# Turning normed tiles by transposing transfers instead of TensorE transposes in a feed-forward, attention, feed-forward block

**Profiler page.** One profiled execution on the slowest core, in us unless ns is written; L12 is line 12 of the kernel. 1 busy time (PEld: TensorE's weight loads), 2 busy tenths in 40 slices (PEclk: granted clock), 3 DMA queues, 4 the chain that ended last, 5 costly groups with the idle time before them and its releaser, 6 DMA issues.

```text
span 1882.5 us, 36562 instructions; the slowest of 8 cores (1866.1 to 1882.5 us)
## 1 busy us (share of the span) xinstructions
PE 1817.3 (97%) x14060; PEld 1201.9 (64%) x14116; DVE 814.3 (43%) x1514; ACT 477.8 (25%) x1083; POOL 94.9 (5%) x137
## 2 busy tenths in 40 slices
PE   4999999998999999999999999999999999999998
PEld 3866665555677777767677777765444465576556
DVE  4037457425454545545454545544113334143421
ACT  2322431211232323333232333331000021233121
POOL 2001021000000000000000000000000000010000
PEclk9999999999999999999999999999999999999999
DMA  9916235299940220404040310464970563032111
GB/s 212 184 56 210 96 121 160 76 67 149 207 81 11 45 44 13 75 12 80 8 81 11 52 38 18 96 159 160 259 264 27 109 116 135 10 126 90 68 59 54
DMA packets 78539, 180.69 MB, mean 96 GB/s; under 512 B 39200, under 2 KB 55584, under 8 KB 63904
## 3 DMA queue, kind: packets, MB, share of 16 engines
q0 software_dynamic: 12912, 86.02, 23.4%
q1 hardware_dynamic: 63552, 86.52, 16.2%
q10 hardware_dynamic: 1904, 5.81, 1.0%
HBM read 168.93 MB, written 59.24 MB: 121 GB/s over the span
## 4 chain that ended last, share of the span: by engine, by line
PE 88%; DMA 5%; SPq 3%; DVE 2%; ACT 1%; issue 1%; POOL 0%; DVEq 0%; ACTq 0%; POOLq 0%
PE R L704 25%; PE R L373 21%; PE R L694 13%; PE R L960 10%; PE R L425 5%; PE R L457 5%; SPq L102 3%; PE pS L793 3%; PE pL L820 2%; PE R L835 2%; PE pS L283 2%; DMA Ob<-od 2%; DMA W1a<-w 2%; DVE lnb L299 1%; DMA y<-Xc 1%
## 5 line engine op out<-in xcount | busy, mean ns | idle before, releaser
L373 PE MATMUL R<-xnTa,W1a 128*128 128x384 bf16 (+2 forms) x2048 | 253.2, 284 | 16.6 <-DMA W1a<-w 8.3
L704 PE MATMUL R<-xn2T,wkS 128*128 128x384 bf16 (+1 forms) x1536 | 253.7, 319 | 4.8 <-DMA xn2T<-xn2d 4.8
L694 PE MATMUL R<-wvS,xn2T 128*128 128x256 bf16 x2176 | 257.2, 273 | 0.0
L704 PE MATMUL R<-xn2T,wqS 128*128 128x384 bf16 (+1 forms) x1536 | 238.3, 309 | 0.0
L802 ACT ACTIVATE Praw<-pS,att 128x384 f32<-128x384 f32 (+1 forms) x256 | 146.9, 574 | 340.1 <-DVE att L799 328.0
L373 PE MATMUL R<-xnTc,W1c 128*128 128x384 bf16 (+1 forms) x1536 | 231.0, 309 | 0.0
L960 PE MATMUL R<-Wo,Ob 128*128 128x512 bf16 x1001 | 223.0, 381 | 4.4 <-DMA Ob<-od 3.2
L694 PEld LDWEIGHTS R<-wvS,xn2T 128*128 128x128 bf16 x2176 | 206.6, 98 | 30.0 <-issue 7.8
L373 PEld LDWEIGHTS R<-xnTa,W1a 128*128 128x128 bf16 x2048 | 177.3, 100 | 72.3 <-issue 17.9
L704 PEld LDWEIGHTS R<-xn2T,wkS 128*128 128x128 bf16 x1536 | 146.6, 98 | 93.8 <-issue 18.3
L704 PEld LDWEIGHTS R<-xn2T,wqS 128*128 128x128 bf16 x1536 | 146.0, 98 | 79.4 <-issue 11.8
(11 more groups left out here) (76 smaller groups left out, 1500.5 us busy)
## 6 DMA issues: line engine op xcount, KB each, us to landing
x1d<-Xa SPq DMA_DIRECT2D x16, 1024.0 KB, 4.2
y<-Xc SPq DMA_DIRECT2D x16, 1024.0 KB, 4.0
Xa<-x POOLq DMA_DIRECT2D x10, 1024.0 KB, 9.0
xn2d<-xna SPq DMA_DIRECT2D x17, 512.0 KB, 5.7
W1a<-w POOLq DMA_DIRECT2D x16, 512.0 KB, 43.1
wkS<-wk POOLq DMA_DIRECT2D x8, 1024.0 KB, 10.7
wqS<-wq POOLq DMA_DIRECT2D x8, 1024.0 KB, 16.8
wvS<-wv POOLq DMA_DIRECT2D x8, 1024.0 KB, 21.2
```

Source lines behind the costliest of these rows:

```text
L373: tok = p.mm(lambda en, c=c: en.matmul(bank[:, 0:w], slot[:, off + c * 128: off + (c + 1) * 128], view(self.xnT, place * D + c * 128, (D, ...
L694: tok = p.mm(lambda e, c=c, o=o: e.matmul(bank[:, 0:256], xn2T[:, o:o + 128], wvS[s][:, c * 256:(c + 1) * 256], start=(c == 0), stop=(c == ...
L704: tok = p.mm(lambda e, c=c: e.matmul(bank[:, 0:w], wS[:, c * 256 + k * 128: c * 256 + (k + 1) * 128], view(xn2T, a * D + c * 128, (D, n), ...
```

**Starting point.**

- time, median of 3 runs: 1876.09 us (1875.85 to 1878.85)
- profiled execution: time: 1884.21 us
- profiled execution: span of the slowest core (4): 1882.5 us
- spans of the 8 cores: 1866.1 to 1882.5 us
- TensorE matmul busy: 1817.3 us, 97%
- TensorE weight load / VectorE / ScalarE / GpSimd busy: 64% / 43% / 25% / 5%
- chain that ended last: TensorE 88%, DMA 5%, SyncE's queue 3%
- mean granted TensorE clock, core 4: 0.995 of full speed

**Computes.**

```python
def _L0_ffn_ref(x, U, V, W1, b1, W2, b2):        # D=2048, K=8, R=64
    h = jax.nn.relu(jnp.einsum('bsd,de->bse', x, W1) + b1)
    alpha = jax.nn.softmax(jnp.einsum('bse,ek->bsk', h, W2) + b2, axis=-1)
    vx = jnp.einsum('krd,bsd->bskr', V, x)
    uvx = jnp.einsum('kdr,bskr->bskd', U, vx)
    return jnp.einsum('bsk,bskd->bsd', alpha, uvx)

x = hidden_states                                 # (4, 4096, 2048) f32
x = x + 0.5 * ffn(layernorm(x))
x = x + attention(layernorm(x))                   # 16 heads of 128, block-banded mask
x = x + 0.5 * ffn(layernorm(x))
```

**Change tried.** In the first layer, tiles 5 to 16 are turned by one transposing transfer each, from the buffer of the normed tile straight to its place in `xnTa`; tiles 0 to 4 stay on TensorE. In the last layer all tiles are turned so, except 8 to 10, whose turns stand between the output pieces of the attention. SyncE issues the transfers, and the buffer of the normed tile is given back when the transfer has landed. In the second block of the first layer the W1 pieces of tile 7 now all come behind those of tiles 5 and 6; the hooks keep their numbers.

```diff
+        def turn_dma(self, sem, b, tok, dst, place, tokens):
+
+            end = p.dma_turn(sem, view(dst, place * D, (128, 16), (1, 128)), b[:, :], tok, *tokens)
+            self.xn.give(b, end)
+            return end
+
@@ def ln1_turn(t):
-        xnT_tok[t] = norm.turn(*norm_b[t], xnTa, place[t],
-                               [first.v_done[place[t]]] if t in before else [])
+        free = [first.v_done[place[t]]] if t in before else []
+        if t < 5:
+            xnT_tok[t] = norm.turn(*norm_b[t], xnTa, place[t], free)
+        else:
+            xnT_tok[t] = norm.turn_dma(S(f"tx{place[t]}"), *norm_b[t], xnTa, place[t], free)
@@ second block of the first layer
-    items = [(0, e) for e in range(14)] + [(1, e) for e in range(14)]
-    items += [(s, e) for e in (14, 15) for s in (0, 1)]
+    items = [(s, e) for s in (0, 1) for e in range(16)]
@@ def ln3_turn(t):
-        xnTc_tok[t] = norm_c.turn(*norm_c_b[t], xnTc, place_c[t], [v_done_c.get(place_c[t])])
+        free = [v_done_c.get(place_c[t])]
+        if 8 <= t < 11:
+            xnTc_tok[t] = norm_c.turn(*norm_c_b[t], xnTc, place_c[t], free)
+        else:
+            xnTc_tok[t] = norm_c.turn_dma(S(f"tc{place_c[t]}"), *norm_c_b[t], xnTc, place_c[t], free)
```

**Predicted.** TensorE was taken to set the time in both feed-forward layers. 25 turns x 0.91 = 22.8 us, plus 4, less 3, gave about 24 us less some contention: 1876 - 24 = 1852 us, between 1840 and 1870.

**Effect.** The edit saved 1.0% of the run time.

The time is 1857.25 us (median; 1854.25 to 1860.13) against 1876.09 us before (1875.85 to 1878.85): the ratio of the means is 0.9895 (95% interval 0.9871 to 0.9919), so about 19.7 us less (1876.9 x 0.0105). The forecast was 1852 us, in a range of 1840 to 1870.

A forecast was written before the change was run, and what follows sets the result against it.

The forecast's parts named there:

- 13 x 0.91 = 11.8 us: Last layer: 13 of 16 tile turns leave TensorE, each giving back its 0.91 us of transposes on the path.
- about 4 us for tile 14: Last layer: the turn's 2.19 us wait for its norm, its slow transposes and the slow matmuls behind it go away.
- 12 x 0.91 us: First layer: the turns of tiles 5 to 16 leave TensorE, each giving back 0.91 us on the path.
- the wait for tile 7's transfer: First layer, second block: landing after 7.5 us leaves TensorE idle about 3 us, giving back about 3 us of gain.
- The strongest case for a slower kernel: Slow transfers miss the next block's W1: some 5 us of waits in each of nine blocks, about 1895 us; slower 0.13.

**Why the prediction was right, and where a term was off.**

The time fell by 19.7 us to 1857.25 us; the prediction had said 24, to 1852. The main cause of the 19.7 us is that the turns left TensorE's queue. A turn brings the values of a normed tile along the partitions. Each had put 16 transposes, 0.91 us, between two W1 products that TensorE could otherwise have run back to back.

**Last layer: right.** The prediction counted 13 x 0.91 = 11.8 us, and about 4 us for tile 14, whose turn had waited 2.19 us for its norm and had run slowly, with the matmuls behind it. With the last layer's turns alone moved, the kernel took 0.9921 of the time before, 14.8 us less, against a predicted 15.8. The layer shrank to 346.5 us on every core, from 358.1 to 360.1 us where TensorE does the turns and hardly waits (the run with the first layer's turns alone moved), and from up to 364.6 us where it waited longest for that norm (3.8 us). That ScalarE lost 50 copies is not the cause: in the last layer of before TensorE had no wait for such a copy, and 358.1 less 11.8 is 346.3.

**First layer: the net was right, its make-up was not, so that it came out was luck.** The prediction counted 12 x 0.91 us less 3 us given back at tile 7 (the last tile of the second block, turned shortly before its W1), about 8 us. With the first layer's turns alone moved the gain was 9 us. But this is a small remainder of a larger gain. On the five undisturbed cores of the change the layer shrank by 16 to 19 us, from 315.3 to 317.2 down to 297.8 to 299.7. Two things were not counted. Three turns between V and U had each held TensorE for another 0.9 us until ScalarE had copied a half out, 2.7 us in all. And the second block's W1, which the sum left about as it was (three turns less, 3 us more of waiting), went from 54.1 to 56.1 us down to 48.2 to 50.0 on these cores, about 6 us. The prediction charged the 3 us in full, though the wait of 1.95 us that stood there went away, and it left out that the granted clock had been 0.54 behind that wait, where two W1 pieces took 1.87 and 1.53 us instead of 1.05.

**The term that was mis-sized is the wait for tile 7's transfer.** The prediction took one landing time, 7.5 us, the median of the transfers from memory at the attention's start, and concluded an idle time of about 3 us on every core. In the change's profiled execution the transfer landed after 5.2 to 5.6 us on six cores and the wait was 0.9 to 1.4 us; on two it landed after 10.1 and 12.8 us, the wait was 5.8 and 8.5 us, and TensorE then ran the next pieces at the lower granted clock (1.87 us instead of 1.05). The time is that of the slowest of eight cores, so the slow landings count and the median does not. With tile 7 turned on TensorE again, in the old order of W1 pieces, the wait was 2.0 us on all cores and the time 0.9846 of before, against 0.9895 with the change. What made some of the landings late was not tested. The transfer comes while loads of two tiles and a store are under way, and the DMA share is 1.1 on the late core; on a core where it landed after 5.4 us the share is as high, so the share alone does not explain it.

**A second loss was not forecast at all.** On one core TensorE stopped for 9.5 us in the middle of a product that waited for no one, at the start of the attention, while three transposing transfers that the kernel had before as well took 47.4 us to issue. It is not the new transfers that cause it: with 21 of the 25 left out, one core stopped for 14.0 us. The traces point to a lack of instructions, though no run tested it. The stops of 9.5, 7.8, 14.0 and 1.4 us, in four kernels (the change, and the ones with the first layer's turns alone moved, with the 21 transfers left out and with tile 7 on TensorE), all begin after exactly 6,075 of TensorE's records in the trace, though the last kernel has 32 instructions more ahead of the place where the others stopped. Three end 1.3 to 1.5 us after a packet of 16 KiB in an instruction queue has arrived; the one of 14.0 us ends 5.5 us after such a packet, which took 8.3 us instead of the 0.9 us of the other three. And the change moved the arrival into the jam. In the kernel before and with the last layer's turns alone moved, that packet came at 358.7 to 367.4 us on all cores, ahead of the attention's first transposing transfer (370.6 to 378.8 us), and no core stopped. With the change TensorE has fewer instructions to go through, the transposing transfers start first (357.6 to 368.5 us), and the packet comes at 377.5 to 399.2 us. The Trainium skill, "Runtime: NRT & Kernel Launch", section "Instruction fetch mechanics", says that an engine fetches its instructions by DMA in blocks of 16 KiB, mostly hidden. The trace agrees with the size; hidden it was not, if this is what the stop is.

**What stays open.** How the 8 us between the change and the run with tile 7 on TensorE divide into the wait for tile 7 and the stops. The stops were absent or short (1.4 us) in the profiled executions wherever tile 7 was on TensorE. When 16 matmuls were left out there, so that TensorE got as many instructions ahead of the attention as in the change, the gain stayed (0.9838), so these 32 instructions are not the reason. The reverse, the change with 32 more instructions, came out between, at 0.9858. The two layers moved alone gained 14.8 and 9 us, 23.8 in sum, and together 19.7; each figure is uncertain by some 5 us, so this shows neither a loss nor none.

**The strongest case for a slower kernel** was that transfers as slow as those at the attention's start would make W1 wait in nine blocks. Slow transfers came: in the last layer the first took 14.6 to 17.8 us to issue. No block of the last layer waited, since a turn is issued at least 19.7 us before its block, and that slow one 54 us before; in the first layer only the second block did.

**What to carry to other kernels.**

Work that an engine does in its own order costs its duration and also every wait of its inputs at that place; moving it to a queue pays both back, where the result is needed long after. Before moving a transfer into a tight place, take the slowest landing in the trace and not the median: with eight cores and one finishing time, the slowest is the one that counts. The best version here moved 24 turns and kept the one whose result was needed at once. And look at what else the shorter program shifts: here the arrival of instructions fell among slow transfers.

**What the runs showed of the hardware.**

- Three transposing transfers of 512 KB from memory, issued together with the weight loads of GpSimd's queue, took 20 to 56 us to issue, varying from core to core in one execution, before the change and after it. In such a stretch the DMA engines were full (share 1.46) at 37 GB/s. Elsewhere a transposing transfer of the same size landed after 4.2 us at best, about 125 GB/s (0.52 MB / 4.2 us); of one of these the 2,048 packets of 256 bytes ran for 2.6 us, about 200 GB/s. The Trainium skill, "Advanced Engine Details and Errata", section "X-Bar Transpose (TRN2)", has transposing transfers as fast as plain ones, at 350 to 400 GB/s; these single transfers came to about half of that.
- TensorE stopped for 7.8 to 14.0 us inside a product, with no wait that the profile shows, in such a stretch; these and a stop of 1.4 us begin at the same count of its instructions, in four kernels.
- After an idle time of 8.5 us the granted clock was 0.50 (1.2 GHz of 2.4), and three W1 pieces of 16 matmuls took 1.87 us instead of 1.05. After one of 1.15 us the pieces took 1.05 us at once.
